# Slot attention and a mixture of experts on one core: GpSimd's operations for the second pair placed later, three tiles kept for TensorE, sums eight tiles sooner

## What was changed

GpSimd's `from_squares`, `from_moments` and `from_tokens` of blocks 2 and 3 stand four to six dispatch steps later. `KEPT` goes from 6 to 3, so GpSimd scatters three more tiles. Of the last four sums VectorE makes two, and TensorE makes two with identity products accumulated in PSUM. The other twelve sums and their asks stand mostly eight tiles (up to nine for some) sooner. `shared_product(0, 1)` on VectorE and `shared_down(0)` on TensorE swap with their neighbours.

```diff
-KEPT = 6
-SHIFT_AT = 116
+KEPT = 3
+LAST_SUMS = 2
+SHIFT_AT = 108
-ASK_AT = [128, 129, 133, 136, 139, 142, 145, 148, 152, 155, 158]
-SUM_AT = [120, 123, 126, 129, 132, 135, 138, 141, 145, 148, 151, 154]
+ASK_AT = [120, 121, 127, 128, 131, 134, 137, 140, 143, 146, 149, 152]
+SUM_AT = [112, 115, 118, 121, 124, 127, 130, 133, 136, 139, 142, 145]
@@ sync_program
                         if g == T:
                             store(0, TQ)
+                        if g == EARLY_SUMS - 1:
+                            store(TQ, TQ)
             for g in range(len(ASK_AT), EARLY_SUMS + TQ):
                 ask_back(g)
-                if g == EARLY_SUMS - 1:
-                    store(TQ, TQ)
@@ gpsimd_program
             dispatch(0, 13)
-            from_squares(2, 5)
             dispatch(0, 14)
-            from_squares(3, 5)
             dispatch(0, 15)
             dispatch(1, 0)
             dispatch(1, 1)
+            from_squares(2, 5)
             dispatch(1, 2)
+            from_squares(3, 5)
             dispatch(1, 3)
-            from_moments(2, 4)
             dispatch(1, 4)
             dispatch(1, 5)
             dispatch(1, 6)
-            from_moments(3, 4)
             dispatch(1, 7)
-            from_tokens(2)
             dispatch(1, 8)
+            from_moments(2, 4)
             dispatch(1, 9)
-            from_tokens(3)
             dispatch(1, 10)
             dispatch(1, 11)
+            from_moments(3, 4)
             dispatch(1, 12)
+            from_tokens(2)
             dispatch(1, 13)
             dispatch(1, 14)
             dispatch(1, 15)
+            from_tokens(3)
@@ vector_program
             exponent_bias(1, 2)
+            shared_product(0, 1)
             find_places(1)
-            shared_product(0, 1)
@@
-                if half == 0:
-                    ve.wait_ge(combined, 1)
+                ve.wait_ge(combined, 1 if half == 0 else 1 + TQ - LAST_SUMS)
@@
-            for g in range(EARLY_SUMS, EARLY_SUMS + TQ):
-                y = last_back if g == EARLY_SUMS + 3 else back[g % 3]
+            for g in range(EARLY_SUMS, EARLY_SUMS + LAST_SUMS):
+                y = back[g % 3]
@@ tensor_program
             rank(1)
+            shared_down(0)
             count_runs(0)
-            shared_down(0)
@@
                     mm = te.matmul(bank(4 + t)[:, 0:D], of_token[k][:, t, :], ybuf[y_place(n)], start=k == 0,
-                                   stop=k == KEPT - 1)
+                                   stop=k == KEPT - 1 and t < LAST_SUMS)
             mm.then_inc(combined, 1)
+            for t in range(LAST_SUMS, TQ):
+                g = EARLY_SUMS + t
+                if t == TQ - 1:
+                    te.wait_ge(row_in[0], 16 * (-(-TILES // ROWBUFS) + 1))
+                else:
+                    te.wait_ge(back_in[g % 3], 16 * (g // 3 + 1))
+                for k in range(TOPK):
+                    mm = te.matmul(bank(4 + t)[:, 0:D], ident[:, :], (last_back if t == TQ - 1 else back[g % 3])[:, k, :],
+                                   start=False, stop=k == TOPK - 1)
+                mm.then_inc(combined, 1)
```

More of the change, by code:

```diff
@@ L256, in build @@
         last_back = place(arena, 0, TOPK, D)
-        of_token = [part(hatT[1][:, :, :], k * TQ * P, TQ, P) for k in range(4)]
-        of_token += [part(tokrow[:, :, :], k * TQ * P, TQ, P) for k in range(KEPT - 4)]
+        of_token = [part(hatT[1][:, :, :], k * TQ * P, TQ, P) for k in range(KEPT)]
         into_token = part(mats[:, 4, :, :], GROUP * E * 3, GROUP)
@@ L1359, in vector_program @@
                     spread_tokens(k)
-            for g in range(EARLY_SUMS, EARLY_SUMS + TQ):
-                y = last_back if g == EARLY_SUMS + 3 else back[g % 3]
[L1363 to L1366, removed]
+            for g in range(EARLY_SUMS, EARLY_SUMS + LAST_SUMS):
+                y = back[g % 3]
+                ve.wait_ge(back_in[g % 3], 16 * (g // 3 + 1))
                 add_half(y, 0).then_inc(dve_seq, 1)
```

## What the kernel has to compute

```python
x = x + slot_attention(cond, ctx, layernorm(x))      # (2, 1024, 256), three rounds
h = layernorm(x).reshape(-1, 256)                    # 2048 tokens
scores = sigmoid(h @ gate_w.T)                       # 32 experts
sc = scores + gate_bias
# the best 4 of 8 groups of experts, then the best TOPK = 8 experts
tki = top_k(masked, 8)[1]
tkw = scores[tki] / (scores[tki].sum() + 1e-20) * 2.5
combine = (one_hot(tki, E) * tkw[..., None]).sum(1)
g = silu(einsum('th,eih->tei', h, w_gate))
u = einsum('th,eih->tei', h, w_up)
routed = einsum('tei,ehi->th', g * u * combine[:, :, None], w_down)
shared = silu(h @ sh_gate.T) * (h @ sh_up.T) @ sh_down.T
out = x + (routed + shared)
```

## The kernel as it stood

| | |
|---|---|
| median of three runs | 616.31 us (616.06 to 619.39) |
| the profiled execution: its own time, its span | 619.57 us, 618.3 us |
| mean granted TensorE clock | 0.971 |
| PE, PEld, DVE, ACT, POOL busy | 566.9 (92%), 424.1 (69%), 411.4 (67%), 372.6 (60%), 363.6 (59%) us |
| chain that ended last | PE 68%, POOL 9%, DVE 8%, DMA 6%, ACT 4% |
| first matmul of the first expert tile | at 337.97 us |
| one-hot products of the kept tiles | 603.01 to 613.5 us; the first 32 in 7.07 us |
| additions of the last four sums on VectorE | 602.68 to 614.55 us |
| last addition and end of the span | to 615.92 us, 618.3 us |

### Profiler output for the unedited kernel

How to read it: one execution, slowest core, us unless ns; L and a number is a source line. 1 busy time by engine, 2 the same in 40 slices (tenths; PEclk the granted TensorE clock), 3 DMA queues, 4 the chain that set the end, 5 groups by cost and what they waited for, 6 DMA issues and landing times.

```text
span 618.3 us, 11543 instructions
## 1 busy us (share of the span) xinstructions
PE 566.9 (92%) x2669; PEld 424.1 (69%) x2669; DVE 411.4 (67%) x1587; ACT 372.6 (60%) x993; POOL 363.6 (59%) x414
## 2 busy tenths in 40 slices
PE   1989989989998797985998999999999999999996
PEld 1666556655766455653666888788788888888875
DVE  7785675986768887659575545444444444588798
ACT  2668888868776745562510666566566666677660
POOL 4334233632143377878777777777777777776630
PEclk9999999999999799998796999999999999999999
DMA  8999200000000023257373899876666666999956
GB/s 276 396 396 375 101 0 2 0 1 0 2 0 1 12 96 118 97 167 301 117 244 144 293 338 326 280 225 201 205 208 210 199 206 212 321 413 403 398 219 242
DMA packets 62063, 119.69 MB, mean 194 GB/s; under 512 B 8667, under 2 KB 45583, under 8 KB 59951
## 3 DMA queue, kind: packets, MB, share of 16 engines
q1 hardware_dynamic: 47935, 76.84, 36.9%
q0 software_dynamic: 13488, 41.04, 17.6%
q10 hardware_dynamic: 576, 1.08, 0.6%
HBM read 61.29 MB, written 57.64 MB: 192 GB/s over the span
## 4 chain that ended last, share of the span: by engine, by line
PE 68%; POOL 9%; DVE 8%; DMA 6%; ACT 4%; issue 3%; SPq 1%; DVEq 0%; POOLq 0%; ACTq 0%
PE ps L2028 20%; PE ps L2048 10%; POOL xrows L606 7%; PE ps L1664 6%; PE ps L1679 5%; PE ps L1887 5%; PE ps L1690 4%; PE ps L1703 4%; PE ps L1650 3%; PE ps L2041 2%; DMA hat<-yrows 2%; DMA hatT<-yrows 2%; PE ps L1799 2%; DMA mats<-in_mats 2%; PE ps L1782 1%
## 5 line engine op out<-in xcount | busy, mean ns | idle before, releaser
L2028 PE MATMUL ps<-arena,mats 128*128 x636 | 165.3, 383 | 0.3 <-issue 0.3
L606 POOL DMA_INDIRECT xrows<-tokrow,place_of x128 | 126.3, 987 | 43.2 <-issue 36.6
L1271 DVE TENSOR_TENSOR mats<-ps,mats 128x128 f32<-128x128 f32 x159 | 46.2, 291 | 104.9 <-ACT mats L1461 101.6
L2028 PEld LDWEIGHTS ps<-arena,mats 128*128 128x128 f32 x636 | 109.1, 192 | 9.7 <-issue 1.1
L2048 PE MATMUL ps<-arena,mats 128*128 x318 | 95.8, 383 | 1.0 <-DVE mats L1278 1.0
L1461 ACT ACTIVATE mats<-ps 128x128 f32<-128x128 f32 x159 | 44.1, 277 | 58.1 <-PE ps L2028 58.1
L1454 ACT COPY mats<-ps 128x256 f32<-128x256 f32 x159 | 57.9, 364 | 14.4 <-PE ps L1887 14.2
L1395 ACT ACTIVATE hat<-tokrow,total 128x256 f32<-128x256 f32 x96 | 47.5, 500 | 17.5 <-DVE tokrow L811 11.6
L1403 ACT ACTIVATE hat<-tokrow,shift,rstd 128x256 f32<-128x256 f32 x96 | 49.7, 591 | 13.0 <-POOL shift L537 13.0
L542 POOL TENSOR_SCALAR var_eps<-variance 128x4 f32<-128x4 f32 x24 | 6.3, 264 | 86.9 <-ACT hat L1395 86.6
L2048 PEld LDWEIGHTS ps<-arena,mats 128*128 128x128 f32 x318 | 48.0, 191 | 13.5 <-issue 2.0
(11 more groups left out here) (239 smaller groups left out, 1145.3 us busy)
## 6 DMA issues: line engine op xcount, KB each, us to landing
hat<-xrows SPq DMA_DIRECT2D x81, 160.0 KB, 3.2
rows<-xrows SPq DMA_DIRECT2D x78, 160.0 KB, 3.6
arena<-in_experts SPq DMA_DIRECT2D x4, 1920.0 KB, 18.9
xrows<-padrow SPq DMA_DIRECT2D x32, 160.0 KB
hat<-yrows SPq DMA_DIRECT2D x5, 1024.0 KB
tokrow<-yrows SPq DMA_DIRECT2D x5, 1024.0 KB, 9.7
hatT<-yrows SPq DMA_DIRECT2D x5, 1024.0 KB, 9.3
xrows<-padrow SPq DMA_DIRECT2D x1, 4960.0 KB
```

The lines of the kernel that those rows point to most:

```text
L606: gp.indirect_dma_start(out=xrows[:, :], out_offset=bass.IndirectOffsetOnAxis(ap=place_of[:, g, k:k + 1], axis=0), in_=tokrow[:, g, :], in ...
L2028: mm = te.matmul(bank(6 + u)[:, 0:2 * I], turned_row[u][:, dc * P:(dc + 1) * P], arena[:, dc * D:(E - 1) * WCOL + (dc + 1) * D][:, bass.ds ...
```

## Measured

The kernel now needs 4.2% more time.

The changed kernel takes 643.06 us (median of 10 runs, 642.41 to 650.08); the kernel before, on the same chips, 618.80 us (median of 10). The ratio is 1.042 with a 95% interval of 1.0387 to 1.0453: slower by 24 to 28 us, where 632 us with a range of 623 to 640 was forecast.

The account below looks back on a forecast made before the run. GpSimd's dispatches were taken to set the pace before 288 us, then TensorE, nearly back to back up to the first expert tile. 616.3 + 12.6 + 3 + 1 = 632.9 us, given as 632, range 623 to 640.

Parts of the forecast that it names:

- The later GpSimd operations: Start, second pair's routing: ten dispatches at 1.26 us put ahead on GpSimd's chain, nothing removed paying for it; +12.6 us.
- the new end: End of kernel: three more tiles scattered, last loads asked 4.9 us later, about 1 us saved by fewer VectorE additions; +1 us.
- The sooner sums: Tile loop: sums keep about their distance to their asks except the third; waits reach TensorE through VectorE; +3 us in all.
- the ninth ask: Tile loop: it waits for tile 127's scatter, finished at about 557 us; its new place comes earlier; within the +3 us.
- The third ask's uneven spacing: Tile loop: asked six tiles sooner, summed eight sooner, leaving some 5 us for a 10.26 us load; within the +3 us.
- The strongest way to the other side: Whole kernel: delayed operations have slack, sooner sums remove VectorE waits and the last four additions; about 612 us; faster 0.06.

## Review

### Why the prediction was wrong

The direction was right, and two of the three costs were mis-sized low: 632 us was forecast, 643.06 us was measured, against 618.80 us before (616.31 us when the forecast was made; 2.5 us of the miss are this). **The largest cost is the one that the forecast put at 3 us: the sums eight tiles sooner.** With the asks and sums alone sooner the kernel took 630.03 us, 11.5 us over the kernel before it. The later GpSimd operations alone cost 8.2 us, the new end alone 6.8 us. Together that is 26.5 us, where the whole change cost 24.3 us by the medians and 24 to 28 by the interval; none of the three pays for another.

- **The later GpSimd operations: forecast 12.6 us, measured 8.2 (5 to 13).** The mechanism was right. GpSimd issued a dispatch every 1.26 us without a gap, so ten dispatches ahead of the second pair's last rstd (the reciprocal deviation that its normalisation waits for) moved it 13 us later, and TensorE had 9.21 us to wait for the second pair's slots, where it had waited for none. The traces show the forecast size as well. From GpSimd's first dispatch to the first expert tile went 132.7 and 132.8 us with the new order and 120.2 us in two traces with the old one that began alike: 12.5 us. The trace of the kernel before took 124.2 us, 3 us of it because the last shared projection ran in 6.68 instead of 3.70 us; the other two traces with the old order show the 3.70 us too, so this gain is not the new order's. Why the timed runs lost less than the traces by their medians is not shown.

- **The sooner sums: forecast 3 us, measured 11.5.** This is the step that failed. An ask is the sync engine's load of 1 MB of result rows, which GpSimd must first have scattered, and VectorE adds them in a sum. The forecast said that the sums keep their distance to their asks except the third, and took the ninth ask's wait for tile 127's scatter as small. That is the place of an ask in the program, not the time at which it can leave. An ask waits until the tiles whose rows it loads have been scattered, and until the buffer that it overwrites is free of rows still to be scattered. GpSimd, with all dispatches of the second pair ahead of the scatters, ran behind TensorE until about 565 us in that run. With the sums alone sooner, the sync engine stood 4.6, 3.6 and 6.9 us in front of the first, third and ninth ask, for tiles 95, 103 and 127, and VectorE, which works in order, waited 3.19, 3.39 and 3.59 us for their loads. TensorE waited for VectorE 10.1 us in all, 9.0 of them at the sums, against 0.8 before, and its tile loop became 10.4 us longer. Before the change no ask but the last four had to wait for a scatter. The third ask's uneven spacing, which the forecast blamed, was not what delayed it: it waited for tile 103, since its load overwrites a buffer whose rows were not all scattered yet. How long these waits are varies from run to run: with the sums sooner and the new end, but the old order, TensorE waited only 4.3 us, in a trace in which GpSimd had begun its dispatches 3.7 us earlier than in the one with 10.1 us, while the first expert tile started at the same time. With all asks and sums four tiles sooner instead of eight, TensorE's wait was 1.6 us and the kernel took 622.47 us, 1 to 5 us over; so the price is not by the tile; the long waits come once the asks overtake the scatters.

- **The ninth ask, in the same 3 us: too early by 8 us.** The forecast had tile 127's scatter finished at about 557 us. Counted back from the last one, it was issued at 554.28 us before the change and at 559.94 when the sums alone came sooner, and the ask that needs it left at 565.10, 5.2 us after that issue. The forecast had left 2.7 us between the two; the rest is that GpSimd issued it 5.7 us later in that run, 2.6 us of which its first dispatch was late already. The Trainium skill (DMA: Bandwidth & Descriptors, "Anatomy of one DMA — SWDGE (gpsimd) path") says that most of the fixed time of such a DMA is the confirmation that the last byte has landed, and not its setup. The traces agree that issue and release are far apart (2.9 to 5.6 us); how that time divides they do not show.

- **The new end: forecast 1 us net, measured 6.8.** The later asks were forecast well: they left at 602.54 us with the end alone changed, where 597.73 plus 4.9 is 602.6. Wrong was what follows. (The forecast's own terms for the end add up to 619.7 us rather than the 620.1 it gave; that is small.) The forecast let one block tile's eight products, 3.5 us, stand behind the last load. In the run two block tiles' products stand one after the other behind the third load: 8.9 us from 612.47 us on, the first eight in 5.41 us at a granted clock of 0.68, after TensorE had waited 5.00 us for the load, and the second eight in 3.62 us at 1.00. VectorE, relieved of two sums, then waited 7.24 us for TensorE. With three tiles kept and all four sums left on VectorE the kernel took 623.11 us, 2 to 6 us over, so the asks that leave 5 us later are, by the medians, the larger part of this cost; the two intervals overlap.

- **The strongest way to the other side** was that the moved operations had slack and that fewer additions on VectorE would pay. Neither came: TensorE had no other work for those 9 us, and VectorE's additions stopped being what the end waits for.

That the order makes the sooner sums dearer, because every scatter comes later with it, was tried: the whole change without the new order took 635.35 us (631.14 to 637.11), 7.7 us less than with it. That is the order's own price (8.2 us alone) and nothing more that the times can show.

What the traces leave open: the changed kernel's profiled execution was 7.5 us slower than its median, though its first dispatch was only 2.9 us later than before the change; why the new order cost 12.5 us in the traces and 8.2 us by the medians; and some of the 1 to 5 us of the sums four tiles sooner. Two parts of the edits were not tried by themselves: the two shared operations that swap with their neighbours, and the tile from which ScalarE instead of VectorE makes a copy.

### What to carry to other kernels

Before a consumer is moved forward in a program, look up what its load has to wait for and when that lands: a wait in the queue that asks is free only as long as the ask comes later than its data. An engine that works through one queue with no gap (GpSimd here) is a clock for all that hangs on it: each item put ahead of another moves that other by its own length, and the slack of everybody who reads it must be counted from landing, not from issue. And work moved to another engine at the end of a kernel helps only if the first engine was what the end waited for after the move too; two sums behind one late load on one engine are a chain. Last, a stretch that became shorter beside the change is the change's only if no trace without the change shows it too.

### What the runs showed of the hardware

The time from a scatter's issue on GpSimd (128 rows of 1 KB) to the release of the ask that waits for it was not constant. For tile 95 it was 2.9 us (516.93 to 519.83) with the sums alone sooner and 3.0 us in the changed kernel (527.18 to 530.17), before any result rows were being loaded. For tiles 103 and 127, with 1 MB loads of result rows in flight, it was 5.3 and 5.2 us, and 5.6 and 5.6 us in the changed kernel. By the formula of the Trainium skill (DMA: Bandwidth & Descriptors, "Anatomy of one DMA — SWDGE (gpsimd) path"), 131 KB would take an estimated 2.3 us. That is near the unloaded case; the loaded ones are twice as long. That the traffic is the cause was not tried by itself.

TensorE's clock lengthened small pieces twice. At the end of the changed kernel the sixteen matmuls of a sum took 6.38 us after 4.96 us of waiting, and the next sixteen 3.62 us; the granted clock over both was 0.73. The Trainium skill (TensorE: Matmul & The Clock Gate, "Part 1: The HAM clock gate") has two levels only, 1.2 and 2.4 GHz, the lower one after idleness; the trace agrees here, the one duration being nearly twice the other. In the kernel before, the clock fell in another way. By the profile TensorE was busy without a gap from 315 to 327 us at a granted clock of 0.97 to 1.00, and from 327 to 331 us, still busy, it had 0.50; the last shared projection before the tiles, 16 matmuls, took 6.68 us there. In four other traces, two of them with the order of the kernel before, the same 16 took 3.70 us. So there the trace does not bear out that idleness comes first, and the 3 us are not the change's.
